# VectorE's one-hots by tensor_tensor, two chunks at once, in a DLRM tower

## The diff under test

Each VectorE instruction compares two chunks at once. Where a table's one-hots are odd in number, or the ring of slots wraps between two, one is made alone. The ids (int32) are broadcast over the chunks, the row numbers (float32) over the samples. The waits on used slots and the counts of ready ones go by the same numbers as before.

```diff
-                for k in range(MADE[s]):
+                k = 0
+                while k < MADE[s]:
                     c = before + k
-                    if c >= SLOTS:
-                        dve.wait_ge(one_hot_used, c - SLOTS + 1)
-                    last = nc.vector.tensor_scalar(one_hot[:, c % SLOTS, start:], ids_all[0:TROWS, s % LOADS, start:],
-                                                   row_of[n][:, k:k + 1], None, ALU.is_equal)
-                    last.then_inc(one_hot_ready, 1)
+                    m = min(2, MADE[s] - k, SLOTS - c % SLOTS)
+                    if c + m > SLOTS:
+                        dve.wait_ge(one_hot_used, c + m - SLOTS)
+                    shape = [TROWS, m, BATCH - start]
+                    nc.vector.tensor_tensor(one_hot[:, c % SLOTS:c % SLOTS + m, start:],
+                                            ids_all[0:TROWS, s % LOADS:s % LOADS + 1, start:].to_broadcast(shape),
+                                            row_of[n][:, k:k + m].unsqueeze(2).to_broadcast(shape),
+                                            ALU.is_equal).then_inc(one_hot_ready, m)
+                    k += m
```

## The computation

```python
e = jnp.stack([tbl_0[ids[:, 0]], ..., tbl_25[ids[:, 25]]], axis=1)     # (512, 26, 128)
combined = jnp.concatenate([dense[:, None, :], e], axis=1)              # (512, 27, 128)
interactions = jnp.einsum('bfd,bgd->bfg', combined, combined)
z = interactions[:, iu, ju]                                             # 351 pairs above the diagonal
h = jnp.concatenate([z, dense], axis=1)
h = jnp.maximum(h @ W_top1 + b_top1, 0.0)                               # 479 -> 512
h = jnp.maximum(h @ W_top2 + b_top2, 0.0)                               # 512 -> 256
y = h @ W_top3                                                          # 256 -> 1
```

## The kernel as it stood

| | before |
|---|---|
| time of the profiled execution | 118.03 us |
| its span | 116.2 us |
| mean granted clock | 0.912 |
| POOL (GpSimd) busy | 74.2 us (64%) |
| DVE (VectorE) busy | 51.2 us (44%) |
| PE busy | 94.3 us (81%) |
| ACT busy | 58.2 us (50%) |
| L256 gathers, 69 | 73.3 us, 1063 ns each, 20.7 us "issue" between them |
| L274 one-hots, 66 | 27.1 us, 474 ns each |
| chain that ended last | POOL 61%, issue 20%, PE 12%, DMA 4% |

### Its profile

How to read it: one execution, slowest core, us unless ns; L and a number is a source line. 1 busy time by engine, 2 the same in 40 slices (tenths; PEclk the granted TensorE clock), 3 DMA queues, 4 the chain that set the end, 5 groups by cost and what they waited for, 6 DMA issues and landing times.

```text
span 116.2 us, 3390 instructions
## 1 busy us (share of the span) xinstructions
PE 94.3 (81%) x1491; PEld 80.5 (69%) x1491; DVE 51.2 (44%) x101; ACT 58.2 (50%) x81; POOL 74.2 (64%) x78
## 2 busy tenths in 40 slices
PE   4908999999999997979999623299967787739993
PEld 4806787888878875769998412269955686639992
DVE  1098797899999998016021080001202401008020
ACT  5061769999999999600861063050412635200223
POOL 3777787777777788767767767767767763000000
PEclk9985599999999999999999995557999999985999
DMA  1799999988999999312212211211211211000000
GB/s 56 216 291 256 241 264 267 224 231 183 216 265 247 263 231 248 112 49 59 61 45 61 58 51 51 62 45 52 61 51 51 72 47 45 6 0 6 0 0 6
DMA packets 6429, 13.80 MB, mean 119 GB/s; under 512 B 2147, under 2 KB 2659, under 8 KB 6414
## 3 DMA queue, kind: packets, MB, share of 16 engines
q1 hardware_dynamic: 4206, 9.05, 31.0%
q0 software_dynamic: 2208, 4.53, 14.8%
HBM read 13.57 MB, written 0.00 MB: 117 GB/s over the span
## 4 chain that ended last, share of the span: by engine, by line
POOL 61%; issue 20%; PE 12%; DMA 4%; POOLq 1%; ACT 0%
POOL emb L256 61%; PE mlp_ps L499 3%; PE gram_ps L598 3%; PE mlp_ps L548 2%; DMA emb<-in_tbl_dram,ids_sb 2%; PE ring L548 2%; DMA ids_sb<-in_ids_dram 2%; POOLq L123 1%; PE ring L560 1%; PE ring L568 0%; PE ring L463 0%; PE pairs_t_ps L511 0%; ACT y_row L408 0%
## 5 line engine op out<-in xcount | busy, mean ns | idle before, releaser
L256 POOL DMA_INDIRECT emb<-in_tbl_dram,ids_sb x69 | 73.3, 1063 | 22.0 <-issue 20.7
L274 DVE TENSOR_SCALAR one_hot<-ids_all,row_of 125x512 fp32r<-125x512 int32 (+1 forms) x66 | 27.1, 474 | 6.3 <-DMA ids_all<-in_picked_ids_dram 4.2
L373 ACT COPY feat_t<-ring 128x512 f32<-128x512 f32 (+2 forms) x20 | 20.5, 1073 | 16.9 <-PE ring L463 16.9
L485 PE MATMUL ring<-one_hot,table_hi 125*128 125x512 f32 (+1 forms) x66 | 18.2, 419 | 3.5 <-ACT table_hi L350 3.5
L463 PE MATMUL ring<-identity,emb 128*128 128x128 f32 x69 | 11.7, 296 | 9.2 <-DMA emb<-in_tbl_dram,ids_sb 7.7
L598 PE MATMUL gram_ps<-feat_t 128*32 128x32 f32 x1024 | 14.1, 201 | 5.4 <-issue 4.7
L326 DVE STREAM_TRANSPOSE pairs<-gram_ps 128x864 f32<-128x864 f32 x4 | 7.6, 1891 | 23.8 <-PE gram_ps L598 23.8
L598 PEld LDWEIGHTS gram_ps<-feat_t 128*32 128x32 f32 x1024 | 11.7, 111 | 7.9 <-issue 7.3
L485 PE MATMUL ring<-one_hot,table_lo 125*128 125x512 f32 (+1 forms) x66 | 17.0, 399 | 0.0
L463 PEld LDWEIGHTS ring<-identity,emb 128*128 128x128 f32 x69 | 8.4, 150 | 12.1 <-DMA emb<-in_tbl_dram,ids_sb 9.7
L485 PEld LDWEIGHTS ring<-one_hot,table_hi 125*128 125x128 f32 x66 | 12.7, 203 | 5.8 <-ACT table_hi L350 3.7
(11 more groups left out here) (33 smaller groups left out, 71.0 us busy)
## 6 DMA issues: line engine op xcount, KB each, us to landing
table_raw<-in_tbl_dram SPq DMA_DIRECT2D x7, 448.0 KB
ids_all<-in_picked_ids_dram SPq DMA_DIRECT2D x9, 256.0 KB, 5.2
table_raw<-in_tbl_dram SPq DMA_DIRECT2D x2, 560.0 KB
emb<-in_tbl_dram,ids_sb POOLq DMA_INDIRECT x69, 3.8
w1p_sb<-in_w_pairs_dram SPq DMA_DIRECT2D x1, 702.0 KB
w_sb<-in_w_dram SPq DMA_DIRECT2D x1, 512.0 KB
table_raw<-in_tbl_dram SPq DMA_DIRECT2D x7, 52.0 KB
dense_t<-in_dense_dram SPq DMA_DIRECT2D x1, 256.0 KB, 6.0
```

Of the source, the lines that this page charges most:

```text
L256: pool.indirect_dma_start(emb[t][:, f - 1, :], None, tables[f - 1], bass.IndirectOffsetOnAxis(ap=ids_sb[:, t, f - 1:f], axis=0),).then_inc ...
L274: last = nc.vector.tensor_scalar(one_hot[:, c % SLOTS, start:], ids_all[0:TROWS, s % LOADS, start:], row_of[n][:, k:k + 1], None, ALU.is_e ...
L373: nc.scalar.copy(feat_v[:, t, :, features[0]:features[-1] + 1].rearrange("p b f -> p f b"), ring[n % RING][:, 0:len(features), :]).then_in ...
L485: last = nc.tensor.matmul(ring[n % RING][:, first:TILES, :], part[:, s % PARTS, k * D:(k + 1) * D], rows, start=(k == 0 and part is table_hi),
```

## Measured

New time over old: 1.0921, so slower.

The changed kernel takes 127.86 us (median of 10 runs, 126.91 to 128.62) against 119.04 us for the kernel before in the same comparison. The medians of all ten runs give 1.074; the ratio on record, 1.0921 with a 95% interval of 1.0818 to 1.1024, leaves out executions more than 1.5% above the fastest of the same kernel, and so counts only two of the ten of the kernel before (116.31 and 117.94 us). By either the changed kernel is slower, by 7% or by 9%.

What follows compares the result with a forecast made beforehand. GpSimd's 69 back-to-back gathers were taken to set the end, waiting longer for VectorE's longer instructions. 118.7 us plus 9 us of added waiting, with the same tail, gave 127.7 us, range 121 to 135.

Steps and rivals of the forecast that it cites:

- 1.22 us for two chunks: VectorE's one-hots: a tensor_tensor making two at once takes 1.22 us, about 1.14 in a chain, for 0.82 before.
- 37 us for the stage's one-hots: VectorE: 66 one-hots become 28 double and 10 single instructions, taking 37 us for 27.
- until the running instruction is over: GpSimd's gathers: each waits at its start for the running VectorE instruction to end; 8.4 us excess before the change.
- about +6: GpSimd's gathers: added delay near +6 us with starts spread evenly over VectorE's instructions.
- The strict beat: GpSimd's gathers miss the next boundary: about 2.1 us each, 23 in 48 us, excess 19 for 8.4, so +10.6.
- The middle: GpSimd's added delay taken as +9 us, between +10.6 and near +6.
- The tail: After the last gather's start: about 19 us of tile 3 follow, kept the same after the change.
- TensorE can absorb the late selections: PE: select 7 and the first gram come about 6 us later, absorbed because PE waits for gathers in later tiles.
- the other side of the bet: GpSimd: new tensor_tensor doesn't hold gathers up, 3.5 us of delay goes, kernel takes 115.2 us; faster by over 2%: 0.08.

## Review

### Why the prediction was right

It forecast 127.7 us, and the kernel takes 127.86 (median; 119.04 before).

**Main cause.** GpSimd, which issues 69 gathers back to back, sets the end, and a gather that starts while VectorE runs a tensor_tensor with both operands in SBUF waits until that instruction is over. The change made these instructions 1.22 us long, where a one-hot by tensor_scalar took 0.48 us. Gathers lost 17.2 us to waiting instead of 8.4, the last one started 8.8 us later (104.74 for 95.91), and the median rose by 8.8 us. The proof is the kernel whose row numbers are read from PSUM: the same 38 instructions, 37.3 us busy for 37.5, but the gathers lose only 3.0 us, the last starts at 90.6, and the kernel takes 118.32 us, 9.5 less than the changed one. The new form by itself costs less than its double length: with one chunk in each tensor_tensor the kernel took 119.88 us, the same as before within the noise (ratio 1.011, 0.998 to 1.024), though that was helped by the beat told below.

**What one VectorE instruction costs.** I forecast 1.22 us for two chunks, and 37 us for the stage's one-hots. Measured: 1217 ns and 37.5 us busy. The size came from table_lo, a tensor_tensor over as many elements, and not from the tensor_scalar that the new one replaces. The Trainium skill, "VectorE: DVE Perf Modes", section "The TRN2 errata — SBUF-src ops pay a fixed extra latency per instruction", gives (N + 151) / 0.96 ns for a float32 tensor_tensor that adds; an estimate by it is 1224 ns at 1024 elements and 691 at 512, and the traces agree within 1% (1217 and 684), with ids in int32 and a broadcast operand.

**How the gathers are held up.** Before, most of the excess already stood where VectorE worked (a gather of 1.62 us ended its wait at the end of a table_lo). After, the waits end in the same way: the gather at 16.04 us takes 1.97, so it got going at 17.07, and VectorE's next double begins at 17.11. The step "until the running instruction is over" is close but not exact: of the gathers before, the one that starts at 39.63 us took 2.58, as it waited out a one-hot and the whole table_lo behind it.

The Trainium skill, "SBUF — State Buffer", section "SBUF: two separate sides", says that VectorE and GpSimd share a pair of ports by an exclusive lock held for a whole instruction, and that VectorE takes it in a two-port mode, or with two SBUF inputs against a GpSimd instruction that reads SBUF. For VectorE's hold the traces agree: with one operand in PSUM the gathers among the one-hots take 0.94 us, with both in SBUF 1.43 and 1.97. They do not show the other half, a gather that shuts VectorE out for its whole length: while gathers of 0.94 us run, doubles still start 1.14 us apart, and the most that VectorE gave was 0.04 us.

**The size of the delay.** Two estimates stood in the prediction, +10.6 us if the beat of the two engines is kept strictly and about +6 if gathers start evenly over the instructions; I took +9 between them. Measured: +8.8 by the medians, +9.6 between the two profiled executions. The strict beat was too dark: I counted 23 gathers in the stage at 2.1 us each (an excess of 0.86 each, which is nearer 20 than my 19), and there were 26 with an excess of 17.2, as the shorter instructions and VectorE's two waits for slots (0.8 us each) let some pass. The middle was a choice, not a calculation, and as the kernel before alone ran from 116.31 to 122.22 us, a hit within 0.2 us is luck; that it is slower, and by several us, is not.

**The beat matters as well as the length.** With one chunk in each instruction the gathers among the one-hots of 512 columns were not held up at all, though VectorE had more work (40.3 us), and the kernel took 119.88 us. Two instructions by themselves take 1.20 us; a gather that got in between them made the second 0.04 longer, and with that they matched the gather's own 1.248. Six per cent shorter instructions, 480 columns for 512, broke this: two take 1.14, the gathers came too late for the change and took 1.40 us, the last one started 8.1 us later, and the kernel took 123.39 us. With four chunks in each instruction gathers took up to 3.04 us and the kernel 134.12. So VectorE's total work orders these kernels wrongly: of the four that make one-hots by tensor_tensor with both operands in SBUF, the slowest has 36.5 us of one-hot work and the fastest 40.3.

**The tail.** I kept it as it was. From the start of the last gather to the end of the span it was 20.3 us before and 21.0 after; the extra 0.7 us is open.

**Where the prediction was off.** It said that TensorE can absorb the late selections, and for the other side of the bet it priced a tensor_tensor that holds nothing up at 115.2 us, with the same tail behind the last gather. The kernel with the row numbers in PSUM is nearly that case (only table_lo still holds gathers). Its last gather starts 5.3 us earlier than before, yet its span is only 0.2 us shorter (116.0 for 116.2) and its time, 118.32 us, is 3 us above that price. Its chain of work that ended last is 61% TensorE, without GpSimd, and from the last gather to the end of the span it takes 25.4 us, 5 more than before. Its first gram starts at 51.97 us, 5.2 us later than before; after the change it was 7.0 us late (53.73 for 46.76), where 6 was forecast. That lateness was hidden behind the slower gathers, not free. I haven't shown how much of the 5 us each engine accounts for.

### What to carry to other kernels

Where GpSimd's gathers set the end, cost a VectorE instruction twice: its own time, and how long it keeps a gather waiting, which depends on its length, its operands' memory and the beat of the two engines. Merging short instructions into a long one can then lose more on GpSimd than it saves on VectorE: from one chunk to two in each tensor_tensor, VectorE's one-hots fell from 40.3 to 37.5 us and the kernel rose from 119.88 to 127.86, in part because the engines fell out of step. The tensor_scalar that stood there before needed only 27.1 us for them. Moving one small operand to PSUM freed the gathers here at no cost in VectorE time; after that, look for the engine that comes next.

### What the runs showed of the hardware that I had not expected

- A tensor_tensor with one operand in PSUM takes as long as with both in SBUF (1224 ns for 1217 at 1024 elements) and doesn't hold gathers up.
- A gather that asks as one VectorE instruction gives way to the next gets in at once, and the engines can lock into step over it: with 512 columns the gathers started within about 0.01 us of every second one-hot, which took 0.72 us for 0.68, through all seven tables of 1000 rows. With 480 columns and 0.57 us between starts, all but a few of the gathers in the same stretch waited 0.46 us. Two one-hots there fall 0.11 us short of a gather's period; with 512 columns they fell 0.04 short, and that was made up. Where between the two the step breaks was not measured.
